# Masked attention on one core: the first transposed half's mask is copied by ScalarE, the transposed maximum moves to the bank of the sums

### Which function is being tuned?

```python
h = jnp.maximum(_layernorm(x, axis=-1), 0.0)
x = x + _L0_gnn_ref(h, adj, adj, L0_gnn_b)      # here A = adj @ h and C - A = b: max over the features of relu(A + b)
h = jnp.maximum(_layernorm(x, axis=-1), 0.0)
x = x + _L1_gnn_ref(h, L1_gnn_w_qkv, L1_gnn_w_proj, L1_gnn_b_proj, L1_gnn_ln_gamma, L1_gnn_ln_beta, adj)

# _L1_gnn_ref: masked attention with 8 heads of 32, then projection and layer norm
qkv = (x @ w_qkv).reshape(b, n, 3, H, hd).transpose(2, 0, 3, 1, 4)
q, k, v = (qkv[0], qkv[1], qkv[2])
attn = jnp.einsum('bhnd,bhmd->bhnm', q, k) * scale
attn = jnp.where(attn_mask[None, None] == 0, -jnp.inf, attn)
attn = jax.nn.softmax(attn, axis=-1)
o = jnp.einsum('bhnm,bhmd->bhnd', attn, v).transpose(0, 2, 1, 3).reshape(b, n, d)
o = o @ w_proj + b_proj
mu = jnp.mean(o, axis=-1, keepdims=True)
var = jnp.mean(jnp.square(o - mu), axis=-1, keepdims=True)
ln = (o - mu) * jax.lax.rsqrt(var + LN_EPS) * ln_gamma + ln_beta
return o + ln
```

### What does the change do?

TensorE no longer lays the mask for the first transposed half (N0 is gone from its lists). ScalarE copies it instead, `mask_n[:, 1]` broadcast over the four batches, into each of the four score banks, behind the row maximum that last read that bank (`lay_first`, N0 to N3, ahead of its M0). The transposed maximum, written before to the first score bank, now goes to the second quarter of the bank of the sums, onto cleared columns; VectorE's memset of the sums clears 256 columns instead of 128. In the transposed scores of both halves the products with the maximum come after all score products of the four batches, instead of after those of each batch, and the waits for that maximum move with them; the value products Y0 wait for it too.

```diff
--- before.py
+++ after.py
@@ -207,6 +207,8 @@
         mask_psum = sem("mask_psum")
         mask_ready = sem("mask_ready")
         pool_zero = sem("pool_zero")
+        laid_first = sem("laid_first")
+        max_cleared = sem("max_cleared")
 
         xg = x.rearrange("(g b) n d -> g n b d", b=G)
         og = out.rearrange("(g b) n d -> g n b d", b=G)
@@ -395,14 +397,16 @@
 
             def transpose_max(t):
                 pe.wait_ge(smax_twice, t + 1)
-                nc.tensor.transpose(sc_ps[0][:, 0, :], smax[:].rearrange("p i s j b -> p (i s j b)"),
-                                    identf[:]).then_inc(maxT_psum, 1)
-
-            def mask_scores_T(g, j, a):
-
-                if j == 0:
-                    pe.wait_ge(clo_ready, g + 1)
-                elif a:
+                if t == 1:
+                    pe.wait_ge(max_cleared, 1)
+                elif t > 1:
+                    pe.wait_ge(sum_cleared, t - 1)
+                nc.tensor.matmul(sum_ps[:, 1, :], smax[:].rearrange("p i s j b -> p (i s j b)"), identf[:], is_transpose=True,
+                                 start=False, stop=True, skip_group_check=True).then_inc(maxT_psum, 1)
+
+            def mask_scores_T(g, a):
+
+                if a:
                     pe.wait_ge(smax_ready, UNITS * (g + 1) + HC)
                 else:
                     pe.wait_ge(p_ready, UNITS * g + HC)
@@ -410,15 +414,20 @@
 
             def scores_T(g, j):
 
-                if g == 0 and j == 0:
-                    pe.wait_ge(pool_const, 6)
-                    pe.wait_ge(act_const, 3)
+                if j == 0:
+                    pe.wait_ge(laid_first, HC * (g + 1))
                 for b in range(G):
                     for k, q in ((qk_hi, qk_hi), (qk_hi, qk_lo), (qk_lo, qk_hi)):
                         for i in range(HC):
                             head = slice(HD * i, HD * (i + 1))
                             nc.tensor.matmul(sc_ps[i][:, b], k[head, g % 2, j, 1, b], q[head, g % 2, j, 0, b],
                                              start=False, stop=True, skip_group_check=True)
+                if j == 0:
+                    pe.wait_ge(clo_ready, g + 1)
+                if g == 0 and j == 0:
+                    pe.wait_ge(pool_const, 6)
+                    pe.wait_ge(act_const, 3)
+                for b in range(G):
                     for i in range(HC):
                         head = slice(HD * i, HD * (i + 1))
                         mm = nc.tensor.matmul(sc_ps[i][:, b], ms_sel[head, G * j + b], crow[head],
@@ -431,6 +440,8 @@
                 if u % PAIR == 0:
                     pe.wait_ge(v_ready, 2 * g + b // 2 + 1)
                     wait(pe, pv_ready, 2 * g + b // 2)
+                if u == PAIR:
+                    pe.wait_ge(clo_ready, min(g + 2, STEPS))
                 if g == STEPS - 1 and u < DC:
                     pe.wait_ge(p_ready, UNITS * g + HC * (u + 1))
                 elif u == 0:
@@ -476,10 +487,10 @@
 
 
 
-            ORDER = ("Q0 Y0 Y1 Y2 Y3 N0 E0 Q1 R0 Q2 R1 K0 S0 O0 Q3 L0 O1 N1 E1 O2 L1 V0 O3 K1 S1 P0 P1 P2 P3 V1 "
+            ORDER = ("Q0 Y0 Y1 Y2 Y3 E0 Q1 R0 Q2 R1 K0 S0 O0 Q3 L0 O1 N1 E1 O2 L1 V0 O3 K1 S1 P0 P1 P2 P3 V1 "
                   "M0").split()
             FIRST = ("Q0 Q1 Q2 K0 S0 Q3 L0 L1 K1 S1 V0 V1 M0").split()
-            LAST = ("N0 Y0 Y1 Y2 Y3 E0 R0 N1 E1 O0 R1 O1 P0 P2 P1 P3 O2 Y0+ Y1+ Y2+ Y3+ O3 R0+ R1+ O0+ O1+ O2+ "
+            LAST = ("Y0 Y1 Y2 Y3 E0 R0 N1 E1 O0 R1 O1 P0 P2 P1 P3 O2 Y0+ Y1+ Y2+ Y3+ O3 R0+ R1+ O0+ O1+ O2+ "
                   "O3+").split()
 
             def step(t, kind, i, k, a, e, d, prep, norm, load):
@@ -496,7 +507,7 @@
                 elif kind == "M" and a:
                     transpose_max(t)
                 elif kind == "N" and e:
-                    mask_scores_T(t - 1, i, a)
+                    mask_scores_T(t - 1, a)
                 elif kind == "E" and e:
                     scores_T(t - 1, i)
                 elif kind == "P" and e:
@@ -568,7 +579,13 @@
             def max_high(t):
                 act.wait_ge(maxT_psum, t + 1)
                 wait(act, clo_ready, t)
-                nc.scalar.activation(cpart[:], sc_ps[0][:, 0, :], ACT.Copy, scale=max_flag[:, 0:1]).then_inc(chi_ready, 1)
+                nc.scalar.activation(cpart[:], sum_ps[:, 1, :], ACT.Copy, scale=max_flag[:, 0:1]).then_inc(chi_ready, 1)
+
+            def lay_first(t, i):
+
+                act.wait_ge(smax_ready, UNITS * t + HC + i + 1)
+                nc.scalar.activation(sc_ps[i][:], mask_n[:, 1].unsqueeze(1).to_broadcast([P, HC, N]),
+                                     ACT.Copy).then_inc(laid_first, 1)
 
             def exps(g, u):
                 j, i = u // HC, u % HC
@@ -608,9 +625,9 @@
 
 
 
-            ORDER = ("R0 Q0 R1 H0 R2 Y0 E0 E1 E2 Q1 E3 C0 B0 Q2 H1 R3 O0 H2 H3 B1 C1 Q3 O1 B2 E4 O2 E5 B3 E6 E7 "
-                  "L0 O3 V0 M0 A0 V1").split()
-            FIRST = ("R0 R1 H0 H1 R2 R3 Q0 Q1 H2 H3 Q2 Q3 Z0 Z1 V0 V1 M0 L0").split()
+            ORDER = ("R0 Q0 R1 H0 R2 Y0 E0 E1 E2 Q1 E3 C0 B0 Q2 H1 R3 O0 H2 H3 B1 C1 Q3 O1 B2 E4 O2 E5 B3 E6 "
+                  "E7 L0 O3 V0 N0 N1 N2 N3 M0 A0 V1").split()
+            FIRST = ("R0 R1 H0 H1 R2 R3 Q0 Q1 H2 H3 Q2 Q3 Z0 Z1 V0 V1 N0 N1 N2 N3 M0 L0").split()
             LAST = ("Y0 E0 E1 E2 E3 C0 B0 B1 E4 E5 E6 E7 C1 O0 B2 O1 A0 B3 O2 Y0+ O3 B0+ B1+ C0+ C1+ O0+ B2+ "
                   "O1+ B3+ O2+ O3+").split()
 
@@ -623,6 +640,8 @@
                     take_v(t, k, i)
                 elif kind == "M" and a:
                     max_high(t)
+                elif kind == "N" and a:
+                    lay_first(t, i)
                 elif kind == "E" and e:
                     exps(t - 1, i)
                 elif kind == "A" and e:
@@ -704,8 +723,11 @@
             def max_low(t):
                 dve.wait_ge(chi_ready, t + 1)
                 wait(dve, st_psum, DC * t)
-                nc.vector.scalar_tensor_tensor(crow[:], sc_ps[0][:, 0, :], -1.0 / MS, cpart[:], ALU.mult,
+                nc.vector.scalar_tensor_tensor(crow[:], sum_ps[:, 1, :], -1.0 / MS, cpart[:], ALU.mult,
                                                ALU.subtract).then_inc(clo_ready, 1)
+                if t == 0:
+                    dve.wait_ge(clo_ready, 1)
+                    nc.vector.memset(sum_ps[:, 1, :], 0.0).then_inc(max_cleared, 1)
 
             def invert_sums(g, part):
 
@@ -715,7 +737,7 @@
                 elif part == 1:
                     dve.wait_ge(rsum_ready, g + 1)
                     nc.vector.tensor_copy(rsum16[:], rsum[:]).then_inc(rsum16_ready, 1)
-                    nc.vector.memset(sum_ps[:, 0, :], 0.0).then_inc(sum_cleared, 1)
+                    nc.vector.memset(sum_ps[:, 0:2, :], 0.0).then_inc(sum_cleared, 1)
                 else:
                     dve.wait_ge(rsum16_ready, g + 1)
                     wait(dve, r_psum, 2 * g)
```

### What did one profiled run look like?

One profiled execution on the slowest core, in us unless ns is written; L12 is line 12 of the kernel. 1 busy time (PEld: TensorE's weight loads), 2 busy tenths in 40 slices (PEclk: granted clock), 3 DMA queues, 4 the chain that ended last, 5 costly groups with the idle time before them and its releaser, 6 DMA issues.

```text
span 735.5 us, 37378 instructions
## 1 busy us (share of the span) xinstructions
PE 706.0 (96%) x16151; PEld 487.9 (66%) x16151; DVE 613.1 (83%) x1482; ACT 505.3 (69%) x1159; POOL 400.5 (54%) x723
## 2 busy tenths in 40 slices
PE   6999999999999999999999999999999999999972
PEld 3466766777666677776667777666777666777651
DVE  3668898889889888888988898898888889888746
ACT  3656777777687767768777676877767687765551
POOL 5415556556645645565565556556455555545346
PEclk9999999999999999999999999999999999999985
DMA  8432554444455344445534344554435455341222
GB/s 196 116 90 60 118 118 90 88 97 109 89 117 119 89 89 94 112 90 117 117 90 90 93 113 90 118 115 90 89 92 116 89 117 111 68 87 34 31 32 57
DMA packets 102819, 70.49 MB, mean 96 GB/s; under 512 B 68368, under 2 KB 101904, under 8 KB 102160
## 3 DMA queue, kind: packets, MB, share of 16 engines
q1 hardware_dynamic: 86288, 51.85, 27.1%
q0 software_dynamic: 16368, 16.25, 16.4%
HBM read 34.54 MB, written 33.03 MB: 92 GB/s over the span
## 4 chain that ended last, share of the span: by engine, by line
PE 91%; DVE 3%; ACT 2%; DMA 1%; issue 1%; POOL 1%; SPq 1%; DVEq 0%; POOLq 0%; ACTq 0%
PE a_ps L349 22%; PE sum_ps L474 12%; PE a_ps L361 11%; PE pv_ps L444 9%; PE sum_ps L447 8%; PE sc_ps L420 7%; PE sc_ps L392 7%; PE sc_ps L370 6%; PE a_ps L331 5%; PE pv_ps L459 2%; PE sc_ps L424 2%; DVE smax L698 1%; DMA x_sb<-in_x 1%; PE a_ps L474 1%; ACT p_sb L578 1%
## 5 line engine op out<-in xcount | busy, mean ns | idle before, releaser
L578 ACT ACTIVATE p_sb<-sc_ps 128x512 f32<-128x512 f32 x256 | 142.8, 603 | 35.7 <-PE sc_ps L424 35.7
L698 DVE TENSOR_REDUCE smax<-sc_ps 128x4 f32<-128x512 f32 x256 | 158.4, 681 | 1.9 <-PE sc_ps L392 1.8
L878 POOL TENSOR_TENSOR oT_lo<-oT,oT_hi 128x256 f16<-128x256 f32 x128 | 84.7, 673 | 97.3 <-ACT oT_hi L591 97.3
L349 PE MATMUL a_ps<-hT,w_hi 128*128 128x512 f16 x512 | 133.0, 383 | 2.3 <-DMA hT<-h_parts 2.1
L444 PE MATMUL pv_ps<-p_sb,v_sb 128*32 128x128 f32 x2048 | 105.5, 276 | 0.4 <-DVE oT L731 0.3
L447 PE MATMUL sum_ps<-p_sb,sel_sum 128*32 128x128 f32 x2048 | 104.4, 273 | 0.2 <-issue 0.2
L686 DVE TENSOR_TENSOR qk_lo<-a_ps,qk_hi 128x512 f16<-128x512 f32 x128 | 86.2, 674 | 18.2 <-ACT qk_hi L565 16.2
L872 POOL TENSOR_TENSOR h_parts<-h_sb,h_parts 128x256 f16<-128x256 f32 x128 | 84.6, 680 | 17.4 <-ACT h_parts L541 14.5
L571 ACT ACTIVATE cpart<-sc_ps,max_flag 128x128 f16<-128x128 f32 x32 | 11.7, 367 | 115.6 <-PE sc_ps L398 115.6
L915 POOL DMA_DIRECT2D out<-y_sb x31 | 41.8, 1347 | 76.4 <-DMA out<-in_x 69.6
L533 ACT ACTIVATE h_sb<-x_sb,shift,rstd 128x256 f32<-128x256 f32 x128 | 78.5, 615 | 6.9 <-POOL shift L865 6.9
(11 more groups left out here) (114 smaller groups left out, 1764.1 us busy)
## 6 DMA issues: line engine op xcount, KB each, us to landing
x_sb<-in_x SPq DMA_DIRECT2D x32, 512.0 KB, 4.0
out<-in_x SPq DMA_DIRECT2D x31, 512.0 KB, 3.6
out<-y_sb POOLq DMA_DIRECT2D x31, 512.0 KB, 5.9
w_sb<-in_L_gnn_w_qkv SPq DMA_DIRECT2D x1, 768.0 KB, 7.1
hT<-h_parts SPq DMA_TRANSPOSE x33, 6.0
out<-t_sb SPq DMA_DIRECT2D x2, 256.0 KB, 2.2
wp_sb<-in_L_gnn_w_proj SPq DMA_DIRECT2D x1, 256.0 KB, 5.2
gamma_sb<-in_L_gnn_ln_gamma SPq DMA_DIRECT2D x1, 128.0 KB, 6.1
```

The source lines that it names most:

```text
L349: mm = nc.tensor.matmul(a_ps[c % 2][:].rearrange("p (b n) -> p b n", b=G), w[:, dc, col:col + P], hT[:, par, part, :, dc], start=(k == 0), ...
L578: nc.scalar.activation(p_sb[:, j, i], sc_ps[i][:], ACT.Exp, scale=SCALE).then_inc(p_ready, 1)
L698: nc.vector.tensor_reduce(smax[:, i, 0, j], sc_ps[i][:], AX.X, ALU.max).then_inc(smax_ready, 1)
L878: nc.gpsimd.tensor_tensor(oT_lo[:, b], oT[:, b], oT_hi[:, b], ALU.subtract).then_inc(olo_ready, 1)
```

### What were the times without the change?

| | before |
|---|---|
| time, median of 3 runs | 735.55 us (735.25 to 737.12) |
| span of the profiled execution | 735.5 us |
| TensorE matmul busy | 706.0 us, 96%, 16151 instructions |
| VectorE busy | 613.1 us, 83% |
| ScalarE busy | 505.3 us, 69% |
| GpSimd busy | 400.5 us, 54% |
| chain that ended last | PE 91%, DVE 3%, ACT 2%, DMA 1%, issue 1%, POOL 1%, SPq 1% |
| mask products (L370) on that chain | 6% of the span |
| granted TensorE clock | 9 tenths or more of full speed in 38 of 40 slices |

### Faster or slower?

The kernel now needs 1.2% more time.

| | before | after |
|---|---|---|
| time, median of 4 runs | 735.6 us (735.25 to 737.12) | 744.43 us (743.32 to 745.35) |
| ratio, 95% interval | | 1.0115 [1.0099, 1.0132], slower |
| span of the profiled execution | 735.5 us | 742.0 us |
| TensorE matmul busy | 706.0 us, 96% | 699.9 us, 94%, 15639 instructions |
| VectorE busy | 613.1 us | 614.7 us |

TensorE has 6.1 us less to do and the span is 6.5 us longer. So TensorE stands still more, and the question is where. (The traces compare 6.5 of the 8.8 us that lie between the medians. A span is about 1.9 us shorter than the time of its own execution, so the span of 735.5 us belongs to an execution of about 737.4 us, at the upper end of the kernel before and not among its middle times.)

The account below looks back on a forecast made before the run. TensorE, busy 96% of the span, was taken as the bound. Removing 0.37 us per step would give about 724 us, but waiting for VectorE leaves 1 to 4 us saved in all: 732.8 us, range 728.5 to 736.8.

Parts of the forecast that it names:

- The mask products, 0.37 us of each step: TensorE, each step: removing one mask product group saves 0.37 us on its path, some 11.8 us over all steps.
- VectorE's chain: Reciprocal, memset and pair of rows before the spread: TensorE waits for it, leaving 0.04 to 0.12 us saved per step.
- the longer memset and what follows it: In VectorE's chain: the memset clears twice the columns, which adds about 0.07 us.
- ScalarE's copies: Four copies of 128x512, about 0.6 us each, fit ScalarE's 3.75 us idle time, ending 0.3 us before the maximum's read.
- Slower by a longer memset or a late maximum, 738.8 us: Longer memset and TensorE's wake-up, or the last copy delaying the maximum, cost 0.1 us per step; slower had chance 0.1.

### Why was the prediction wrong?

The prediction was 732.8 us (728.5 to 736.8), probably faster; measured were 744.43 us against 735.6, 1.15% slower.

- **The main cause, and the step that failed.** The prediction summed what the products save and what the waits for VectorE and ScalarE take back. That sum had no term for the number of instructions itself. TensorE ran out of instructions in six steps. The change takes 16 weight loads and 16 products from each step and adds one wait, so that TensorE's stream goes from 1023 to 992 instructions a step. It is read in packets of 16 KB, 256 instructions (124 packets for 31,859 records). At 1023 the borders between packets (taken at the earliest place where a read is seen to start) lay at nearly the same places of every step, and from the third step on each read ended 2.06 us or more before it was needed. At 992 they drift by 32 a step. When a border comes at the transposed maximum, the read is late (it started 3.4 to 3.65 us after the earliest place seen for it), and the 256 instructions that follow are used up in 4.2 to 4.3 us; in two of the six steps the border came 32 instructions ahead of the maximum, the read was 5.3 us late, and the 256 were used up in 5.8 us. TensorE stopped in mid-group for 1.6 to 2.0 us from start to start, 9.6 us in all by the profile's waits.
- **It is shown by count alone.** With 32 idle instructions (sixteen weight loads and sixteen one-column products that are overwritten) put back into each step and the whole change kept, the kernel took 734.0 us and had no such stop. With the same kernel and 128 idle instructions more in the first step only, which put the border at the maximum in every step, it took 782.7 us and stopped 30 times for 44.5 us. With the 32 idle instructions a step added to the kernel before, whose borders then drift by 31 a step, it took 764.1 us against 736.1.
- **The mask products, 0.37 us of each step, lie on TensorE's path.** Right: the transposed scores now follow the sums directly. The prediction was also right not to expect the whole 0.37 us.
- **VectorE's chain gives most of it back at the spread** of the inverted sums, for which TensorE then has to wait. The mechanism was right: TensorE's weight loads wait 26 times, 15.4 us, for the inverted sums, where they waited twice before. Both terms were mis-sized, in opposite ways: the longer memset and what follows it cost 0.12 us, not 0.07, and the spread started 0.06 us after the chain's end, not 0.17 to 0.25. An undisturbed step gained 0.17 us (21.32 for 21.49), where 0.04 to 0.12 was forecast. Over 30 steps that is 5 us.
- **ScalarE's copies cost nothing.** Right in the steady steps: the last ends 0.27 us before the transposed maximum is read, 0.3 was estimated. Missed was the first transposed half, where TensorE waits 1.0 us for them; the time from the first transposed maximum to the second grew by 1.2 us.
- **Slower by a longer memset or a late maximum, 738.8 us.** This was the one way to a slower kernel that the prediction named, at a chance of 0.1, and it was not what happened: the undisturbed steps are faster, and the time of 744.43 us came by the instruction stream.
- **Where the 6.5 us of the span (735.5 to 742.0) come from.** The six stopped steps are 11.9 us longer than six undisturbed ones. That holds the stops and, by an estimate from the same groups of products elsewhere, 1.4 us of slower clock in one step: after its stop of 2.0 us the granted clock was 0.57 for 4 us, near the lower of its two levels (1.2 of 2.4 GHz; the lines stand below). The first steps add 1.0 us. The gain of 0.18 us a step takes off 5.4, and the last steps take off 1.2: 11.9 + 1.0 - 5.4 - 1.2 = 6.3, near the 6.5 seen. (Between the medians it is 8.8 us; the span before is that of one of its longer executions.)
- **Why the read is late there** is settled in part. The 512 KB copy of x to the output, issued at the same moment, accounts for 32 of 44.5 us where the border is pinned: with the copy issued 4.7 to 5.3 us later the stops there fell to 12.2 us, and the kernel from 782.7 to 761.5 us. But others came up at 7.4 us elsewhere, and where the border drifts (the changed kernel without idle instructions) the later copy left the time at 743.3 us, with sixteen shorter stops in place of six. With no other transfer under way, the read still started 2.3 us after the earliest place seen. That TensorE's wait for the maximum, just ahead of the border, holds the request back would fit this; it was not tried.

The slower clock, in the windows of the changed kernel (window: its us, then busy us of PE, PEld, DVE, ACT and POOL with counts, then the granted clock, DMA share, GB/s): 0.57 right after the stop, 1.00 again in the next 4 us.

```profile
426.00:430.00 4.00, 4.00 (x32) 1.78 (x21) 0.87 (x2) 2.81 (x6) 0.00 (x0) 0.57 0.89 131
430.00:434.00 4.00, 4.00 (x84) 2.51 (x83) 3.30 (x6) 3.12 (x9) 2.81 (x5) 1.00 0.09 18
```

The Trainium skill, Runtime: NRT & Kernel Launch, section Instruction fetch mechanics, states that each engine's instructions come in blocks of 16 KiB, 256 instructions, by a DMA queue of the sequencer's own, and calls the cost of a border "mostly hidden". The packets of this trace agree with the block (124 of 16 KB for 31,859 records). That the cost is hidden holds for the kernel before, with no stop at a border in its score products, and not after the change, with 9.6 us in six stops; there the measurement decides. The Trainium skill, Advanced Engine Details and Errata, section ISA Cache, has only two such blocks held at a time; every stop here, one block behind the place where a read first could start, agrees with that.

### What carries over to other kernels?

Removing instructions is a change of its own: when TensorE is 96% busy with many small products, count its instructions per loop step, and see by how much that count misses a multiple of 256. A count that misses it lets the borders drift (six stops here at 992, seventeen at 1055). A multiple is no cure by itself, as it keeps the border at one place: at one place the kernel took 734.0 us, at another 782.7 us. Look in the trace for "issue" inside a group of products that has no wait; if all such stops lie a multiple of 256 instructions apart, shift the borders with cheap instructions before judging the change. A test with such padding separates the work of a change (here 0.3% faster) from its effect on the stream (1.15% slower in sum).

### What did the runs show of the hardware that was not expected?

- TensorE can stop for 0.7 to 2.1 us within sixteen products that wait for nothing, where the read of its next 256 instructions is late: 30 times with the border pinned at the transposed maximum, never with it 128 instructions away.
- It went on 1.27 to 1.53 us after the read's packet had ended (273.27 to 274.67 us in the stop shown), so a read must end well ahead of its use; one that ended 0.88 us ahead still left a gap of 0.45 us.
- One packet of 16 KB took about 1 us itself (0.88 to 1.6 us in the changed kernel, 2.2 us at most in the other runs). What varied was its start, from at once to 5.9 us after the earliest place seen in the changed kernel, and to 7.0 us with the border pinned and the copy late.
- Sixteen extra loads and sixteen one-column products cost 0.06 us a step, on the same 32x32 tiles as the products behind them; no other shape was tried.
